# A graph kernel in which TensorE fetches the rows of 32 chunks of edges in place of 22

### What does this kernel compute?

```python
seg = lambda v: jax.ops.segment_sum(v, dst, num_segments=n)
xs = x[src]
deg_w = jnp.maximum(seg(edge_weights), 1.0)
deg_c = jnp.maximum(seg(jnp.ones_like(edge_weights)), 1.0)
norm = edge_weights / jnp.sqrt(deg_w[src] * deg_w[dst])
gcn = seg(norm[:, None] * xs) @ Wgcn + bgcn
sage = x @ Wsage_s + seg(xs) / deg_c[:, None] @ Wsage_n + bsage
agg_w = seg(edge_weights[:, None] * xs)
gin = ((1.0 + gin_eps) * x + agg_w) @ Wgin + bgin
gconv = x @ Wgc1 + agg_w @ Wgc2 + bgc
eop = seg(edge_weights[:, None] * jax.nn.relu(xs + edge_attr)) @ Wedge + bedge
ops = jnp.stack([gcn, sage, gin, gconv, eop])
return jnp.einsum('k,knd->nd', weights, ops)
...
x = _layernorm(x + that)
```

### What does the change do?

There are 16 early, 32 picked and 148 late chunks in place of 14, 22 and 160. Each picked chunk takes 4 slots in place of 6, two tiles in each; the plain steps at the end go from three to one. The keys of the one-hots and the attributes of a picked chunk are loaded in halves with a semaphore for each half. Some buffers move into others, and the broadcast of the degree rows is issued behind the last attribute loads in place of before them.

```diff
@@ -43,10 +43,10 @@
 ACCS = 4
 LAG = 4
 STEPS = CHUNKS // UNROLL
-EARLY = 14
-PICKED = 22
+EARLY = 16
+PICKED = 32
 HEAD = 3
-PACED = 3
+PACED = 5
 BASE = EARLY + PICKED
 LATE = CHUNKS - BASE
 LATE_STEPS = LATE // UNROLL
@@ -71,15 +71,15 @@
 NODE_TILES = 4
 NODE_GROUPS = -(-NT // NODE_TILES)
 SPLIT = 7
-SLOTS = 6
+SLOTS = 4
 HALF = TILES // 2
 UNITS = 2 * PICKED
 TURN_CHUNKS = 2
 TURN_STEPS = TURN_CHUNKS * SLOTS // UNROLL
 ROUNDS = PICKED // TURN_CHUNKS
-PLAIN = 3
+PLAIN = 1
 ROUND = 1.5 * 2.0 ** 23
...
@@ -191,8 +191,7 @@
-        e_key = sb("e_key", [P, PICKED, TILES])
-        e_digit = scratch[:, 0:PICKED * TILES]
+        e_digit, key_flat = (scratch[:, k * PICKED * TILES:(k + 1) * PICKED * TILES] for k in range(2))
...
-        rows_sb = sb("rows_sb", [NT, 2, P])
+        rows_sb = sums[0:NT, 1, NT * TROW:NT * TROW + 2 * P].rearrange("t (k p) -> t k p", k=2)
...
-        def tiles_of(r):
-
-            return (((0, 0),), ((0, 1),), ((0, 2), (0, 3)), ((1, 0),), ((1, 1),), ((1, 2), (1, 3)))[r]
-
-        HOT_BLOCKS = {0: (0, 0), 2: (0, 1), 3: (1, 0), 5: (1, 1)}
 
         def node_tiles(k):
 
@@ -461,31 +456,46 @@
                     if c < EARLY:
                         load_early(c)
                 sp.wait_ge(key_stored, 16)
-                with sp.Fori(0, ROUNDS) as s:
+
+                def load_keys(c, k, begun):
+
+                    if begun:
+                        sp.wait_ge(node_hot_made, (v * PICKED + c - 1) * 4 + 1)
+                    sp.dma_start(key_all[:, k * CHUNK:(k + 1) * CHUNK], key_rows[bass.ds(c * CHUNK, CHUNK)].rearrange(
+                        "(a e) -> a e", a=1).to_broadcast([P, CHUNK])).then_inc(key_loaded[k], 16)
+
+                def load_unit(c, half):
+
+                    sp.wait_ge(relu_g, (v * PICKED + c) * 2 + half + 1)
+                    sp.dma_start(attr_g[:, half].rearrange("p j d -> p (j d)"), edge_attr[bass.ds((c + EARLY) * CHUNK, CHUNK), :].rearrange(
+                        "(p j) d -> p (j d)", p=P)[:, half * HALF * D:(half + 1) * HALF * D]).then_inc(attr_g_loaded[half], 16)
+
+                def turn(s, begun=True):
                     for m in range(TURN_CHUNKS * SLOTS):
-                        c = s * TURN_CHUNKS + m // SLOTS
-                        if m == 3:
-                            sp.wait_ge(early_product, (v + 1) * EARLY + 1)
-                            sp.wait_ge(node_hot_made, (v * PICKED + c) * 4 + 1)
-                            sp.dma_start(key_all, key_rows[bass.ds(c * CHUNK, TURN_CHUNKS * CHUNK)].rearrange(
-                                "(a e) -> a e", a=1).to_broadcast([P, TURN_CHUNKS * CHUNK])).then_inc(key_loaded, 16)
+                        k, r = m // SLOTS, m % SLOTS
+                        c = s * TURN_CHUNKS + k
                         if m % 2:
                             load_attributes(EARLY_STEPS + s * TURN_STEPS + m // UNROLL, m % UNROLL // 2)
-                        if m % SLOTS == 4:
-                            sp.wait_ge(early_product, (v + 1) * EARLY + 1)
-                            sp.wait_ge(relu_g, (v * PICKED + c) * 2 + 2)
-                            sp.dma_start(attr_g.rearrange("p s j d -> p (s j d)"), edge_attr[bass.ds((c + EARLY) * CHUNK, CHUNK), :].rearrange(
-                                "(p j) d -> p (j d)", p=P)).then_inc(attr_g_loaded, 16)
-                for i in range(LATE_STEPS - PLAIN, LATE_STEPS - 1):
-                    for half in range(2):
-                        load_attributes(i, half)
+                        if r == 1:
+                            if begun or k:
+                                load_unit(c - 1, 1)
+                            else:
+                                sp.wait_ge(early_product, (v + 1) * EARLY + 1)
+                            load_keys(c, k, begun)
+                        if r == 3:
+                            load_unit(c, 0)
+
+                turn(0, begun=False)
+                with sp.Fori(1, ROUNDS) as s:
+                    turn(s)
+                load_attributes(LATE_STEPS - 1, 0)
+                load_unit(PICKED - 1, 1)
+                load_last()
                 sp.wait_ge(rows_stored, 16)
                 sp.wait_ge(picked, (v + 1) * (UNITS * HALF) + HALF)
                 for k in range(2):
                     sp.dma_start(early_flat[k * D:(k + 1) * D, 0:NPAD],
                                  degree_rows[k:k + 1, :].to_broadcast([D, NPAD])).then_inc(rows_spread, 16)
-                load_attributes(LATE_STEPS - 1, 0)
-                load_last()
 
             full, rest = N // NT, N % NT
             cut, n_out = full - full % 16, 0
@@ -676,14 +686,14 @@
                     act.wait_ge(summed_g, v * UNITS + n + 1)
                     nc.scalar.activation(feat_g[:, half, :, 0:D], attr_g[:, half], ACT.Relu).then_inc(relu_g, 1)
 
-                def hot_nodes(s, n, keys, half, pair):
+                def hot_nodes(s, n, k, half, pair):
 
                     made = v * (2 * UNITS) + n * 2 + pair
                     to, tile = node_hot[:, 2 * pair:2 * pair + 2], half * HALF + 2 * pair
-                    act.wait_ge(key_loaded, (v * ROUNDS + s + 1) * 16)
+                    act.wait_ge(key_loaded[k], (v * ROUNDS + s + 1) * 16)
                     act.wait_ge(picked, made * 2 + 2)
                     for a in range(SPLIT):
-                        last = nc.scalar.activation(to[:, :, a], keys[:, tile:tile + 2], ACT.Square, bias=minus_ids[:, a:a + 1])
+                        last = nc.scalar.activation(to[:, :, a], keys_of[k][:, tile:tile + 2], ACT.Square, bias=minus_ids[:, a:a + 1])
                     last.then_inc(node_far, 1)
                     act.wait_ge(node_far, made + 1)
                     nc.scalar.activation(to, to.bitcast(F32), ACT.Relu, bias=ones[:, 0:1], scale=-2.0).then_inc(node_hot_made, 1)
@@ -691,19 +701,17 @@
                 def turn(s, begun=True):
                     for m in range(TURN_CHUNKS * SLOTS):
                         c, r = s * TURN_CHUNKS + m // SLOTS, m % SLOTS
-                        if r in HOT_BLOCKS:
-                            half, pair = HOT_BLOCKS[r]
-                            hot_nodes(s, 2 * c + half, keys_of[m // SLOTS], half, pair)
+                        hot_nodes(s, 2 * c + r // 2, m // SLOTS, r // 2, r % 2)
                         late_chunk(EARLY_STEPS + s * TURN_STEPS + m // UNROLL, m % UNROLL)
                         if r == 0 and (begun or m):
                             relu_unit(2 * c - 1, 1)
-                        if r == 3:
+                        if r == 2:
                             relu_unit(2 * c, 0)
 
                 far_sources(0, 0, 0)
                 with act.Fori(0, EARLY_STEPS - 1) as i:
                     early_step(i)
-                early_step(EARLY_STEPS - 1, EARLY % UNROLL, following=False)
+                early_step(EARLY_STEPS - 1, following=False)
                 act.wait_ge(rows_spread, v * 32 + 1)
                 turn(0, begun=False)
                 with act.Fori(1, ROUNDS) as s:
...
@@ -930,6 +937,7 @@
             dve.wait_ge(table_split, 2)
             dve.wait_ge(x_flip_used, NODE_GROUPS)
             dve.wait_ge(table_stored, 16)
+            dve.wait_ge(rows_stored, 16)
             nc.vector.memset(sums[:, 1], 0.0).then_inc(sums_zeroed, 1)
             dve.wait_ge(sums_zeroed, 2)
             nc.vector.tensor_copy(iota_ps, iota_b[:])
@@ -1008,7 +1016,7 @@
                     dve.wait_ge(pick_summed, it + 1)
                     nc.vector.tensor_copy(w_g, weights)
                     nc.vector.tensor_tensor(out=wroot_g, in0=weights, in1=feat_g[:, half, :, 2 * D], op=ALU.mult)
-                    dve.wait_ge(attr_g_loaded, (v * PICKED + c + 1) * 16)
+                    dve.wait_ge(attr_g_loaded[half], (v * PICKED + c + 1) * 16)
                     nc.vector.tensor_tensor(out=attr_g[:, half], in0=attr_g[:, half], in1=feat_g[:, half, :, D:2 * D],
                                             op=ALU.add).then_inc(summed_g, 1)
                     dve.wait_ge(summed_g, it + 1)
@@ -1030,14 +1038,16 @@
                         features(i, u)
                         if r in (1, 3) and (begun or m > SLOTS):
                             dve.wait_ge(added_g, v * UNITS + 2 * c + (r == 3))
-                        elif m == 0 and not begun:
-                            dve.wait_ge(early_added, v * EARLY + EARLY + 1)
+                        elif m < 2 and not begun:
+                            dve.wait_ge(early_added, v * EARLY + EARLY + m)
                         add(i * UNROLL + u - LAG, u - LAG, firsts[u])
                         weigh_hots(i, u)
+                        if m == 0 and not begun:
+                            add_early(EARLY - 1, EARLY - LAG + 1)
                         if r:
-                            for half, k in tiles_of(r - 1):
-                                pick(2 * c + half, c, half, (k,))
-                            if r == 3:
+                            half, pair = (r - 1) // 2, (r - 1) % 2
```

(25 more changed lines are left out.)

### Where does the old version spend its time?

The page is one execution under the profiler, slowest core; times in us unless marked ns, Lnnn a source line. Parts: engine busy times, 40 slices in busy tenths (PEclk is TensorE's granted clock), DMA queues, the critical chain, the costliest instruction groups (busy, mean ns, idle before and its releaser), DMA issues.

```text
span 1815.7 us, 23032 instructions
## 1 busy us (share of the span) xinstructions
PE 1188.7 (65%) x6229; PEld 1080.2 (59%) x6229; DVE 957.8 (53%) x2582; ACT 717.3 (40%) x1181; POOL 1338.6 (74%) x1410
## 2 busy tenths in 40 slices
PE   2007677676767777777777677767776767775246
PEld 1006677576766666666666566657675766675246
DVE  6995777544544445444444444454545454545226
ACT  4994333333343434242424242434343434341004
POOL 7777777777777777777777777777777777777770
PEclk9999977888888898888888988888888888888667
DMA  5112434322222222222222222222222222222521
GB/s 115 25 25 66 157 119 120 98 57 63 69 57 69 63 57 69 57 74 57 57 69 63 57 69 57 75 57 57 69 63 57 69 63 69 57 57 62 110 52 38
DMA packets 81254, 124.63 MB, mean 69 GB/s; under 512 B 28855, under 2 KB 30630, under 8 KB 80008
## 3 DMA queue, kind: packets, MB, share of 16 engines
q0 software_dynamic: 44544, 48.32, 13.5%
q1 hardware_dynamic: 34966, 74.37, 12.6%
q10 hardware_dynamic: 1650, 1.04, 0.3%
HBM read 120.23 MB, written 3.40 MB: 68 GB/s over the span
## 4 chain that ended last, share of the span: by engine, by line
POOL 68%; issue 23%; DVE 4%; PE 3%; DMA 2%; POOLq 1%; SPq 0%; DVEq 0%
POOL ring L562 65%; POOL early_x L528 3%; DVE early L873 2%; DMA ring<-node_table,e_src 1%; PE psum L1262 1%; PE psum L1344 1%; PE psum L1345 1%; PE psum L1283 0%; DMA sums<-in_dst 0%; POOLq L559 0%; DVE ring L1077 0%; DVE sums L1066 0%; DVE e_dst L786 0%; POOLq L560 0%; DVE least L762 0%
## 5 line engine op out<-in xcount | busy, mean ns | idle before, releaser
L562 POOL DMA_INDIRECT ring<-node_table,e_src x1280 | 1225.3, 957 | 392.1 <-issue 390.2
L1262 PE MATMUL psum<-ring 128*128 128x120 f32 x2560 | 455.7, 351 | 440.5 <-DVE ring L1077 439.2
L1262 PEld LDWEIGHTS psum<-ring 128*128 128x128 f32 x2560 | 422.4, 258 | 485.0 <-DVE ring L1077 388.6
L1283 PE MATMUL psum<-table_hi,node_hot 128*128 128x462 f32 x1232 | 494.7, 402 | 0.0
L1283 PE MATMUL psum<-table_lo,node_hot 128*128 128x462 f32 x1232 | 475.5, 386 | 0.0
L652 ACT ACTIVATE ring<-attr 128x512 f32<-128x512 f32 x160 | 100.8, 630 | 796.6 <-DVE attr L956 796.6
L953 DVE TENSOR_TENSOR psum<-e_w,ring 128x8 f32<-128x8 f32 x160 | 30.6, 191 | 704.2 <-DMA ring<-node_table,e_src 704.2
L1283 PEld LDWEIGHTS psum<-table_hi,node_hot 128*128 128x128 f32 x1232 | 251.3, 204 | 27.4
L1283 PEld LDWEIGHTS psum<-table_lo,node_hot 128*128 128x128 f32 x1232 | 247.1, 201 | 26.9
L686 ACT ACTIVATE node_hot<-early,minus_ids 128x256 fp32r<-128x256 f16 x616 | 254.0, 493 | 1.6 <-DMA early<-key_rows 1.6
L689 ACT ACTIVATE node_hot<-node_hot,ones 128x1792 fp32r<-128x1792 f32 x88 | 157.5, 1790 | 2.9
(11 more groups left out here) (160 smaller groups left out, 615.4 us busy)
## 6 DMA issues: line engine op xcount, KB each, us to landing
attr<-in_edge_attr SPq DMA_DIRECT2D x79, 512.0 KB
ring<-node_table,e_src POOLq DMA_INDIRECT x1280
early<-in_edge_attr SPq DMA_DIRECT2D x36, 256.0 KB, 2.8
src_all<-in_src SPq DMA_DIRECT2D x7, 1024.0 KB, 5.6
early<-key_rows SPq DMA_DIRECT2D x11, 512.0 KB, 3.7
early_x<-degree_rows SPq DMA_DIRECT2D x2, 1568.0 KB, 18.5
early_x<-in_x,early_idx POOLq DMA_INDIRECT x112
node_table<-sums SPq DMA_DIRECT2D x1, 1666.0 KB, 5.9
```

What stands on the lines that cost most here:

```text
L562: nc.gpsimd.indirect_dma_start(out=feat[:, u, j, D:BLOCK], out_offset=None, in_=table, in_offset=bass.IndirectOffsetOnAxis(ap=e_src[:, c + ...
L1262: last = nc.tensor.matmul(to[:, 0:3 * WINDOW], features[:, j, 0:2 * D], hots[:, j].rearrange("p k n -> p (k n)"), start=(j == 0), stop=(j ...
L1283: last = nc.tensor.matmul(pick_ps[k % 2], node_hot[:, k, a], part[:, a * SPLIT:(a + 1) * SPLIT].rearrange("p b c -> p (b c)"), start=a == ...
```

### How fast was the old version?

| | |
|---|---|
| time, median of 3 runs | 1821.38 us (1820.0 to 1823.28) |
| profiled execution | 1817.52 us, span 1815.7 us |
| mean granted TensorE clock | 0.854 |
| TensorE matmul busy | 1188.7 us (65%) |
| VectorE busy | 957.8 us (53%) |
| ScalarE busy | 717.3 us (40%) |
| GpSimd busy | 1338.6 us (74%) |

### What did the forecast say?

The prediction took GpSimd's issuing of indirect gathers to bound the kernel. From 1821 us it took 121 us for late chunks and added 21 us for early ones: 1722 us, range 1706 to 1752.

### Did it help?

Faster: a run takes 5.6% less time than it did.

The changed kernel takes 1719.52 us (median of 8 runs, 1717.76 to 1721.98) against 1821.81 us of the kernel before, measured beside it. The ratio is 0.9439, 95% interval 0.9429 to 0.945. The profiled execution took 1719.81 us, its span is 1718.0 us. The medians differ by 102.3 us; what follows compares the two profiled executions, and that of the kernel before was on the fast side of its runs (1817.52 us).

The account below looks back on a forecast made before the run.

Parts of the forecast that it names:

- GpSimd's gathers bound the kernel: Whole chain: GpSimd issuing indirect gathers sets the pace; with its issue gaps it fills 91% of the chain.
- The twelve late chunks less: Row of late gathers: 160 chunks become 148, at 10.1 us each, 121 us less on the path.
- The two early chunks more: Ahead of the first late gather on GpSimd: 16 more early gathers at 1.34 us, 21 us more.
- TensorE's slot with two tiles would fit: Picking slots: TensorE needs about 8.1 us plus 0.5 us for half a unit product, 8.6 us within 10.1 us.
- VectorE and ScalarE were put at about 6 us a slot: Picking slots: two tiles in each bring VectorE from 4.8 and ScalarE from 3.9 us busy to about 6 us.
- The way in which it would have ended slower: 128 picking slots: TensorE still waits 2.7 us for VectorE, 12.8 us each, ending near 2060 us; chance of slower 0.07.

### Why was the prediction right?

The main cause: the kernel ends when GpSimd has issued its row of indirect gathers, and the change makes that row 96 late gathers shorter and 16 early gathers longer. The stretch from the first late gather to the last became 121.1 us shorter, and it starts 24.3 us later. The forecast was 1722 us; 1719.52 us was measured. Step by step:

- That GpSimd's gathers bound the kernel was right. From the first late gather to the last, GpSimd waited for another engine 1.5 us of 1493 us, and its gaps are those of issuing. Undoing part of the change, with 24 chunks fetched by TensorE in place of 32 and all else left as changed but for ten more plain steps, gave 1797.2 us: 77.7 us more for 64 more gathers. Taking one gather of eight from nearly every late chunk gave 1550.6 us, 169 us less. Leaving out half of TensorE's picking matmuls left the time where it was (1719.57 us).
- The twelve late chunks less were priced at 10.1 us each, 121 us; the stretch of late gathers became 121.1 us shorter (1614.1 to 1493.0). That the two agree so closely is partly chance: in the kernel before, the first late gather lay beside a wide VectorE instruction and took 3.96 us in place of 0.94. In the changed kernel that hold-up lies ahead of the stretch, while the other late gathers became slightly slower (1.260 to 1.262 us on average).
- The two early chunks more were priced at 21 us; the first late gather starts 24.3 us later (158.0 to 182.3). Of this, 1.9 us stood ahead of the first early gather already: GpSimd waited 3.9 us for its indices to land in place of 2.0 us. The other 22.4 us are the 16 gathers, 20.0 us at 1.25 us each, and about 2.5 us (an estimate from the timelines) because VectorE's splitting of the node table now holds up early gathers alone, where part of it held up the first late one. No run took this term by itself.
- That TensorE's slot with two tiles would fit, at about 8.6 us under 10.1 us, was right. With the gathers cut to six a chunk TensorE became the limit (busy 396 of 400 us, one run), and the slot took 8.25 us. So 1.8 us of a 10.0 us slot were left.
- VectorE and ScalarE were put at about 6 us a slot; they were busy 5.8 and 5.4 us.
- The way in which it would have ended slower was that TensorE's wait for VectorE (2.7 us ahead of a slot's chunk product) would be added to its full slot. It was not: the wait was idle time left by GpSimd's pace, and it shrank as TensorE's share of the slot grew. Ahead of the late chunks' products it came to 439.2 us in the kernel before, 191.7 in the changed kernel, 65.9 with seven gathers a chunk and 10.7 with six; with half of the picking matmuls left out of the changed kernel it was 437.2 us again.

The first late gather of the kernel before, and the VectorE instruction beside it (start, length):

```profile
158.03 3.96 POOL L562 DMA_INDIRECT ring<-node_table,e_src  x1 [2.29 <-issue]
```

```profile
157.66 3.52 DVE L929 TENSOR_TENSOR table_lo<-sums,ring 128x3234 fp32r<-128x3234 f32 x1
```

The rows of TensorE's wait for VectorE (us in total, times, longest), in the order named above:

```profile
PE psum L1262 <- DVE ring L1077: 439.2, 134, 21.9
PE psum L1272 <- DVE ring L1087: 191.7, 103, 18.6
PE psum L1273 <- DVE ring L1088: 65.9, 53, 18.8
PE psum L1273 <- DVE ring L1088: 10.7, 4, 3.8
PE psum L1272 <- DVE ring L1087: 437.2, 133, 12.0
```

The product's two lengths show in TensorE's timeline of the changed kernel (start, length, instructions, idle before):

```profile
906.54 2.04 PE L1272 MATMUL psum<-ring 128*128 128x120 f32 x16 [0.28 <-DVE ring L1087]
...
916.59 3.66 PE L1272 MATMUL psum<-ring 128*128 128x120 f32 x16 [2.09 <-DVE ring L1087]
...
926.89 1.95 PE L1272 MATMUL psum<-ring 128*128 128x120 f32 x16
...
936.40 2.04 PE L1272 MATMUL psum<-ring 128*128 128x120 f32 x16 [1.64 <-DVE ring L1087]
```

Idle times of 0, 0.28 and 1.64 us stand ahead of products of 2 us, one of 2.09 us ahead of 3.66 us. Elsewhere in this trace waits of 1.7 to 2.0 us stand ahead of both lengths, so these rows set no limit. The granted clock of the stretch with the long product, and of one with a short product (window in us, its length, busy us of PE, PEld, DVE, ACT and POOL; granted clock, DMA share, GB/s):

```profile
916.60:920.20 3.60, 3.60 (x17) 3.60 (x18) 2.08 (x4) 3.57 (x7) 2.83 (x3) 0.53 0.69 213
926.90:928.80 1.90, 1.90 (x19) 1.90 (x18) 1.90 (x5) 0.00 (x0) 1.59 (x2) 1.00 0.20 37
```

So the long product ran near the lower of the clock's two levels, 1.2 of 2.4 GHz. The Trainium skill, "TensorE: Matmul & The Clock Gate", section "HAM oscillation — how this bites in real kernels", tells of a kernel whose TensorE waits between bursts of matmuls and starts each burst at the lower clock; the trace agrees for this product, with 0.53 behind a wait of 2.09 us, and not for those that kept 1.00. From 600 to 1000 us the granted clock was 0.87 in the kernel before, with TensorE busy 292 us, 0.96 in the changed kernel, with 349 us, and 1.00 with six gathers a chunk, with 396 us. The time did not come from the clock, though: with half of the picking matmuls left out the clock was 0.845 over the span in place of 0.933, and the kernel took 1719.57 us in place of 1719.52.

The loads in halves and the later broadcast of the degree rows cost and brought next to nothing that the traces show. In both kernels VectorE's longest wait for a gather lies just behind the issue of that broadcast (14.0 us, 23.0 before), which points to the broadcast without proving it; but from the last gather's start to the end it is 42.7 us in place of 43.6. No run moved the broadcast alone.

### What carries over to other kernels?

Where one engine issues without a pause from start to end, price a change by the number of its instructions, ahead of the steady stretch as well as in it: two counts gave the time here within 3 us, with some help from chance. Then ask of each engine that takes over the work how long its fullest slot is when it does not idle, since its length beside today's idle time is longer than it will be. To learn how much room is left, take work from the bounding engine until another one shows up in the chain: here TensorE needs 8.25 us of a 10.0 us slot. A third tile in a slot, 14 matmuls that start 0.21 us apart in the trace, would take 3.0 us by estimate and not fit.

### What did the runs show of the hardware?

A gather's issue occupies GpSimd for 0.94 us in the median, but some gathers that overlapped wide VectorE instructions took much longer. In the changed kernel, GpSimd first:

```profile
151.82 2.75 POOL L538 DMA_INDIRECT early_x<-in_x,early_idx  x1 [0.30 <-issue]
154.87 0.95 POOL L538 DMA_INDIRECT early_x<-in_x,early_idx  x1 [0.30 <-issue]
...
157.37 2.51 POOL L538 DMA_INDIRECT early_x<-in_x,early_idx  x1 [0.30 <-issue]
162.06 1.25 POOL L538 DMA_INDIRECT early_x<-in_x,early_idx  x1 [2.18 <-issue]
```

and VectorE at the same time:

```profile
151.72 2.02 DVE L930 TENSOR_TENSOR digit_hot<-scratch,iota_b 128x1792 bf16<-128x1792 f32 x1
153.67 3.51 DVE L934 TENSOR_SCALAR ring<-sums 128x3234 int32<-128x3234 int32 x1
157.22 1.85 DVE L935 CAST table_hi<-ring 128x3234 fp32r<-128x3234 f32 x1
158.97 3.52 DVE L936 TENSOR_TENSOR table_lo<-sums,ring 128x3234 fp32r<-128x3234 f32 x1
```

In the first and the third row the gather is longer by about what is left of the VectorE instruction when it starts: 1.8 us beside the 2.02 us comparison, 1.6 us beside the 1.85 us cast. Width alone does not do it: the gather at 154.87 us, beside a 3.51 us instruction with one input, kept its 0.95 us. Beside the 3.52 us subtraction with two inputs GpSimd's gap grew from 0.30 to 2.18 us and the gather behind it to 1.25 us. The comparison is sized by the number of picked chunks: in the kernel with 24 of them it took 1.56 us, and the gather beside it 2.15 us. The Trainium skill, "SBUF — State Buffer", section "Who interferes with whom", says that VectorE in a mode that uses both ports and GpSimd block each other for a whole instruction; the cast agrees with that, since it took 1.85 us where the TENSOR_SCALAR instruction of the same size took 3.51, and the gather beside it was held up 1.6 us. Of a VectorE instruction with two inputs in SBUF the page says that it blocks GpSimd's reads, and it infers that making descriptors is not held up; here the gather beside such an instruction was stretched to 2.75 us. These gathers read their row numbers from a buffer in SBUF, so the rule on reads may be what is seen here; whether the inference on descriptors fails as well, no run tells. That the port is the cause was read from the overlap, not tried.
